# Expert tiles as one stream of steps in a two-layer mixer kernel: outputs through the bank ring, dW by batch, bias product ahead of dW, gathers spread out

## What was changed

The 40 tiles become 42 steps: step k runs the down product of tile k-2, then the up product of tile k. The table STEPS spreads them over ten chunks from the last of block 0 to the first of block 3, in one to four places within a chunk. Down products go tile by tile through the ring, where ScalarE copies them out, and no longer through bank 7. The dW products run batch by batch with the parity of the head innermost, and wait for both halves of eg. The product that adds the bias for the next keys is issued before dW for one parity and after it for the other. The gathers have a buffer for each of the four blocks, and their counts by chunk change, as do those of the scatters; the last block's routed rows are summed into the same accumulation as its output. The diff is cut to its core; the ring's and ScalarE's lists follow TensorE's order.

```diff
@@ -116,7 +116,7 @@
         xg = sb("xg", [P, 2, 4, D])
         xgT = sb("xgT", [P, 2, NB])
         ybuf = sb("ybuf", [P, 2, 4, D])
-        got = sb("got", [P, 2, 8, D])
+        got = sb("got", [P, NBLK, 8, D])
         acc = sb("acc", [P, TOK])
         b1t = sb("b1t", [P, QUADS * 4 * KC])
         pos = sb("pos", [P, 2 * NT], U32)
@@ -128,7 +128,7 @@
         w_init = sb("w_init", [P, QD])
         e_init = sb("e_init", [P, NH * HD])
         gg = sb("gg", [P, NH * HD])
-        gb = sb("gb", [P, NH * HD])
+        gb = got[:, 0].rearrange("p k d -> p (k d)")
 
 
         work = sb("work", [P, 12288])
...
+        TILES = 4 * QUADS
+        STEPS = {(0, 3): 5, (1, 0): 5, (1, 1): 2, (1, 2): 6, (1, 3): 5,
+                 (2, 0): 5, (2, 1): 2, (2, 2): 6, (2, 3): 5, (3, 0): 1}
+        assert sum(STEPS.values()) == TILES + 2
+
+        def steps_before(i, c):
+            return sum(n for at, n in STEPS.items() if at < (i, c))
+
+        def steps_of(i, c, a, z):
+            n, at = STEPS.get((i, c), 0), steps_before(i, c)
+            return range(at + min(a, n), at + min(z, n))
+
+        def ring_tiles(steps):
+            for k in steps:
+                if k == 0:
+                    ring.append((("qt", 0, 0), r_act))
+                if k >= 2:
+                    ring.append((("y", k - 2, 0), r_act))
+                if (k + 1) % 4 == 0 and k + 1 < TILES:
+                    ring.append((("qt", (k + 1) // 4, 0), r_act))
+                if k < TILES:
+                    ring.append((("mu", k, 0), r_act))
...
             if i == 0:
                 ring_shared(0)
-            if qs:
-                ring_quad(qs[0])
-                ring_tiles(qs[0], 0, 1, 2, 3)
+            ring_tiles(steps_of(i, 0, 3, 9))
             ring_pair("w", i, 0, r_dve)
 
             ring_pair("kt", i, 1, r_act)
             if i:
                 ring_pair("v", i - 1, 3, r_act)
+            ring_tiles(steps_of(i, 1, 0, 1))
             ring_each("q", i, r_act)
+            ring_tiles(steps_of(i, 1, 1, 9))
...
@@ -429,7 +441,7 @@
 
             def weights_in(k):
                 if k >= 3:
-                    sp.wait_ge(d_pe, k - 2)
+                    sp.wait_ge(r_pe, ring_no["y", k - 3, 0] + 1)
                 e = sp.value_load(tile_e[0:1, k:k + 1], min_val=0, max_val=EXP - 1)
                 sp.dma_start(wtile[:, k % 3, 0], a["mw1"][:, bass.ds(e, 1), :]).then_inc(w_ld[k % 3], 16)
                 sp.dma_start(wtile[:, k % 3, 1].rearrange("p (k d) -> p k d", d=D),
...
-                    if n in (0, 5):
-                        comb_of(1 if n == 0 else 2)
+                    if n in (3, 7):
+                        comb_of(1 if n == 3 else 2)
             comb_of(3)
             for i in range(NBLK):
...
@@ -542,16 +557,14 @@
                     if k == 0 and b == 0:
                         for n in range(2):
                             pool.wait_ge(y_st[n], QUADS // 2 * 16)
-                    if k == 0 and b >= 2:
-                        pool.wait_ge(f_pe, b - 1)
-                    pool.indirect_dma_start(got[:, b % 2, k, :], None, ys_dram, bass.IndirectOffsetOnAxis(
-                        ap=pos[:, at:at + 1], axis=0)).then_inc(g_ld[b % 2], 16)
-
-            def rows(i, count):
+                    pool.indirect_dma_start(got[:, b, k, :], None, ys_dram, bass.IndirectOffsetOnAxis(
+                        ap=pos[:, at:at + 1], axis=0)).then_inc(g_ld[b], 16)
+
+            def rows(i, c):
                 if i == 0:
-                    scatter_rows(min(count, 2 * NT - moved["out"]))
+                    scatter_rows((12, 12, 8, 0)[c])
                 if i == NBLK - 1:
-                    gather_rows(8)
+                    gather_rows((0, 12, 12, 8)[c])
 
             pool.wait_ge(ln_out.sem, ln_out.at(2 * NBLK - 1, 1))
             split_tokens(0)
@@ -561,11 +574,13 @@
                         pool.wait_ge(z_ve.sem, z_ve.at(i, 2 * c + p + 1))
                         pool.tensor_tensor(small[:, 16 + 8 * p:24 + 8 * p], small[:, 8 * p:8 * p + 8],
                                            small[:, 384:392], ALU.pow).then_inc(z_r.sem, 1)
-                    rows(i, 10)
+                    if c == NCH - 1:
+                        query_deviations(i, c - 1)
+                    rows(i, c)
                     if c == NCH - 2 and i + 1 < NBLK:
                         pool.wait_ge(r_pe, ring_no["t", i, (NCH - 1, 1)] + 1)
                         split_tokens(i + 1)
-                    if c or i:
+                    if c < NCH - 1 and (c or i):
                         query_deviations(*((i, c - 1) if c else (i - 1, NCH - 1)))
...
+            def tile_up(k):
+                n, t = divmod(k, 4)
+                pe.wait_ge(r_act, taken_no["qt", n, 0])
+                pe.wait_ge(w_ld[k % 3], 32 * (k // 3 + 1))
+                to = free("mu", k, 0)
+                for f in range(KC):
+                    mm = pe.matmul(to[:, f * P:(f + 1) * P], wtile[:, k % 3, 0, f * P:(f + 1) * P],
+                                   xgT[:, n % 2, t * P:(t + 1) * P], start=True, stop=True)
+                mm.then_inc(r_pe, 1)
+
+            def tile_down(k):
+                pe.wait_ge(r_act, taken_no["mu", k, 0])
+                to = free("y", k, 0)
+                for f in range(KC):
+                    mm = pe.matmul(to[:, 0:P], hidt[:, k % 2, f], wtile[:, k % 3, 1, f * P:(f + 1) * P],
+                                   start=(f == 0), stop=(f == KC - 1))
+                mm.then_inc(r_pe, 1)
+
+            def tiles(steps):
+                for k in steps:
+                    if k == 0:
+                        slots_turned(0)
+                    if k >= 2:
+                        tile_down(k - 2)
+                    if (k + 1) % 4 == 0 and k + 1 < TILES:
+                        slots_turned((k + 1) // 4)
+                    if k < TILES:
+                        tile_up(k)
...
             def through(to, x, w, i, c, done, first):
 
 
-                for p in range(2):
-                    if not first:
-                        pe.wait_ge(z_es.sem, z_es.at(i, 2 * c + p + 1) if done is q_pe else z_es.at(i, 2 * c + p - 1))
-                    pe.matmul(bank(to + p), mat(M_NEG), by_parity(e_init if first else esum, p), start=True, stop=False,
-                              skip_group_check=True)
                 if not first:
                     pe.wait_ge(r_dve, taken_no["w", i, (c if done is q_pe else c - 1, 1)])
                 for p in range(2):
@@ -776,58 +791,74 @@
                                            w(r, b, q), start=False, stop=True, skip_group_check=True)
                     mm.then_inc(done.sem, 1)
 
+            def key_bias(i, c, p):
+                if c:
+                    pe.wait_ge(z_es.sem, z_es.at(i, 2 * c + p - 1))
+                else:
+                    pe.wait_ge(z_xh.sem, z_xh.before(i, 2 * NCH))
+                pe.matmul(bank(p), mat(M_NEG), by_parity(esum if c else e_init, p), start=True, stop=False,
+                          skip_group_check=True)
+
             def keys_through(i, c):
                 if c:
                     through(0, xkT, lambda r, b, q: wst[r, b, q * HD:(q + 1) * HD], i, c, z_pe, False)
                 else:
                     pe.wait_ge(r_act, taken_no["k", i, NQ - 1])
...
                 pe.wait_ge(q_n.sem, q_n.at(i, 2 * c) if c else q_n.before(i, 2 * NCH))
                 if c == 0:
                     pe.wait_ge(r_act, taken_no["q", i, NQ - 1])
+                pe.wait_ge(z_es.sem, z_es.at(i, 2 * c + 2))
+                for p in range(2):
+                    pe.matmul(bank(2 + p), mat(M_NEG), by_parity(esum, p), start=True, stop=False,
+                              skip_group_check=True)
                 through(2, xqT, lambda r, b, q: wst[r, b, q * HD:(q + 1) * HD], i, c, q_pe, False)
 
             def updates(i, c):
                 pe.wait_ge(r_act, taken_no["kt", i, (c, 1)])
                 to = [free("w", i, (c, b)) for b in range(BPB)]
-                for p in range(2):
-                    pe.wait_ge(z_eg.sem, z_eg.at(i, 2 * c + p + 1))
-                    for b in range(BPB):
-                        for q in range(NQ):
+                pe.wait_ge(z_eg.sem, z_eg.at(i, 2 * c + 2))
+                for b in range(BPB):
+                    for q in range(NQ):
+                        for p in range(2):
                             r = slice(64 * b, 64 * b + 64)
                             nat = slice((2 * q + p) * HD, (2 * q + p + 1) * HD)
                             mm = pe.matmul(to[b][64 * p:64 * p + 64, q * HD:(q + 1) * HD],
                                            ktok[r, nat], eg[r, nat], start=True, stop=True,
                                            skip_group_check=True)
-                        if p:
-                            mm.then_inc(r_pe, 1)
+                    mm.then_inc(r_pe, 1)
...
+            def project_rest(i, a, z):
+                pe.wait_ge(r_act, taken_no["v", i, (z - 1, 1)])
```

(143 more changed lines are left out.)

52 lines of the change are left out of this document (15 added, 37 removed).

## What the kernel has to compute

```python
# TTT attention: 16 heads of 64, four chunks of K=64 tokens, one after another
def step(carry, inp):
    W, bb = carry
    xq_c, xk_c, xv_c = inp
    ...                                     # eta from a sigmoid
    Z1 = xk_c @ W + bb                      # "keys through"
    x_hat = (Z1 - mu) / std
    ...                                     # grad_x from x_hat, gamma, xv_c - xk_c
    dW = einsum('bhkc,bhkd->bhcd', eta * xk_c, grad_x)
    db = (eta * grad_x).sum(-2, keepdims=True)
    Wn, bn = (W - dW, bb - db)
    Zq = xq_c @ Wn + bn                     # "queries through"
    out = xq_c + g * ((Zq - mu2) / std2) + be
    return ((Wn, bn), out)
# MoE: 8 experts, top 2 of sigmoid scores, hidden 512
hdn = gelu(x @ w1[e] + b1[e]);  y = hdn @ w2[e] + b2[e]
routed = sum over the two experts of share * y;  plus a shared expert times 0.1
x = x + attention(xn) + routed + shared
```

## Where the time went without the edit

| | before |
|---|---|
| median of three runs | 839.37 us (836.91 to 851.84) |
| the profiled execution, its own time | 854.69 us |
| its span in the trace | 852.9 us |
| TensorE (PE) busy | 723.4 us, 85% |
| VectorE (DVE) busy | 417.9 us, 49% |
| ScalarE (ACT) busy | 313.4 us, 37% |
| GpSimd (POOL) busy | 219.9 us, 26% |
| mean granted TensorE clock | 0.904 of full speed |

### Its profile

How to read it: one execution, slowest core, us unless ns; L and a number is a source line. 1 busy time by engine, 2 the same in 40 slices (tenths; PEclk the granted TensorE clock), 3 DMA queues, 4 the chain that set the end, 5 groups by cost and what they waited for, 6 DMA issues and landing times.

```text
span 852.9 us, 13533 instructions
## 1 busy us (share of the span) xinstructions
PE 723.4 (85%) x5279; PEld 472.2 (55%) x5279; DVE 417.9 (49%) x835; ACT 313.4 (37%) x595; POOL 219.9 (26%) x166
## 2 busy tenths in 40 slices
PE   5879999999979698898897778898968699888567
PEld 3333443434547565675576666664766675565443
DVE  0461405032174988793745260816735428686620
ACT  4523434352354333243244344413443442342121
POOL 0560000000000768830320320111303125536520
PEclk8789899999877779799999999989999999998558
DMA  8800000000000020034003434030052400001100
GB/s 312 281 1 0 13 0 12 0 12 0 12 1 4 27 71 32 21 102 124 2 1 106 144 102 146 23 104 1 2 161 87 136 14 27 26 2 38 38 13 12
DMA packets 34284, 47.11 MB, mean 55 GB/s; under 512 B 3355, under 2 KB 19379, under 8 KB 33716
## 3 DMA queue, kind: packets, MB, share of 16 engines
q1 hardware_dynamic: 32180, 42.14, 15.2%
q0 software_dynamic: 2048, 4.20, 1.6%
HBM read 36.82 MB, written 9.50 MB: 54 GB/s over the span
## 4 chain that ended last, share of the span: by engine, by line
PE 71%; DVE 10%; ACT 8%; issue 7%; POOL 3%; DMA 1%; DVEq 0%; ACTq 0%; SPq 0%
PE ps L679 9%; PE ps L765 7%; PE ps L630 7%; PE ps L775 6%; PE ps L802 5%; PE ps L622 5%; PE ps L733 4%; PE ps L821 4%; PE ps L744 3%; ACT work L1043 3%; PE ps L704 2%; PE ps L816 2%; POOL got L547 2%; PE ps L613 2%; PE ps L614 2%
## 5 line engine op out<-in xcount | busy, mean ns | idle before, releaser
L521 POOL TENSOR_TENSOR small<-small 128x8 f32<-128x8 f32 x32 | 52.6, 1658 | 170.7 <-DVE small L1276 170.6
L562 POOL TENSOR_TENSOR small<-small 128x8 f32<-128x8 f32 x32 | 51.8, 1635 | 101.4 <-DVE small L1268 101.4
L733 PE MATMUL ps<-xgT,wtile 128*128 128x128 f32 x320 | 44.1, 284 | 33.3 <-issue 20.6
L802 PE MATMUL ps<-l 64*64 64x64 f32 x1024 | 62.1, 239 | 9.8 <-DVE l L1345 9.7
L513 POOL CAST xb_s<-xn 128x512 fp32r<-128x512 f32 x4 | 2.4, 611 | 261.8 <-DVE xn L1157 197.5
L802 PEld LDWEIGHTS ps<-l 64*64 64x64 f32 x1024 | 59.9, 151 | 14.7 <-issue 14.7
L1043 ACT ACTIVATE work<-ps,b1t 128x128 f32<-128x128 f32 x160 | 45.0, 372 | 59.1 <-PE ps L733 59.1
L775 PEld LDWEIGHTS ps<-wst,work 64*64 64x64 f32 x1792 | 51.3, 139 | 24.4 <-issue 22.2
L765 PE MATMUL ps<-l,mats 128*128 128x512 f32 x112 | 61.7, 679 | 2.9 <-issue 2.9
L1014 ACT ACTIVATE sq<-ps 128x512 f32<-128x512 f32 x32 | 19.2, 599 | 122.4 <-PE ps L775 122.3
L630 PE MATMUL ps<-work,l 128*128 128x512 f32 x128 | 57.8, 611 | 5.9 <-ACT work L961 5.9
(11 more groups left out here) (221 smaller groups left out, 1343.2 us busy)
## 6 DMA issues: line engine op xcount, KB each, us to landing
wtile<-in_mw SPq DMA_DIRECT2D x80, 256.0 KB, 3.0
xs_dram<-ybuf SPq DMA_DIRECT2D x1, 2560.0 KB, 20.1
xg<-xs_dram SPq DMA_DIRECT2D x10, 256.0 KB, 3.7
ys_dram<-ybuf SPq DMA_DIRECT2D x10, 256.0 KB, 4.6
l<-in_h SPq DMA_DIRECT2D x2, 1024.0 KB, 7.6
x_sb<-in_xT SPq DMA_DIRECT2D x1, 1024.0 KB, 5.0
x_dram<-x_sb SPq DMA_DIRECT2D x4, 256.0 KB, 2.4
acc<-x_dram SPq DMA_DIRECT2D x1, 1024.0 KB, 4.8
```

The lines of the kernel that those rows point to most:

```text
L521: pool.tensor_tensor(small[:, 240 + 8 * p:248 + 8 * p], small[:, 224 + 8 * p:232 + 8 * p], small[:, 384:392], ALU.pow).then_inc(q_r.sem, 1)
L562: pool.tensor_tensor(small[:, 16 + 8 * p:24 + 8 * p], small[:, 8 * p:8 * p + 8], small[:, 384:392], ALU.pow).then_inc(z_r.sem, 1)
L733: mm = pe.matmul(to[:, f * P:(f + 1) * P], wtile[:, k % 3, 0, f * P:(f + 1) * P], xgT[:, n % 2, t * P:(t + 1) * P], start=True, stop=True)
L802: mm = pe.matmul(to[b][64 * p:64 * p + 64, q * HD:(q + 1) * HD], ktok[r, nat], eg[r, nat], start=True, stop=True, skip_group_check=True)
```

## On the chip

Faster: a run takes 4.4% less time than it did.

| | before | after |
|---|---|---|
| median of ten runs | 850.61 us (836.91 to 854.8) | 809.52 us (802.33 to 817.06) |
| the profiled execution, its own time | 854.69 us | 811.79 us |
| its span in the trace | 852.9 us | 810.0 us |
| TensorE (PE) busy | 723.4 us | 707.2 us |
| VectorE (DVE) busy | 417.9 us | 417.0 us |

The change makes the kernel faster: the ratio after to before is 0.9555, 95% interval 0.9479 to 0.9632, and the medians lie 41.1 us apart. The ratios in this document compare only the faster executions of each kernel, those within about 1.5% of its fastest, while the medians take all of them, so here the ratio stands for 38 us and the medians for 41. The kernel before was run seven more times here, and its median rose from 839.37 to 850.61 us, so the gain and the end time have to be judged apart. TensorE is busy only 16 us less, so most of what was gained is idle time.

The account below looks back on a forecast made before the run. TensorE was taken to bound the middle, 372 to about 755 us, then a chain of waits through GpSimd. 839.4 - 16 (dW) - 8 (tiles) - 25 (tail) = 790 us, range 768 to 812 with 8 chances in 10.

Parts of the forecast that it names:

- dW: In 16 updates, the 64 dW passes drop from 3.40 to 1.91 us; 24 us less, of which 16 us stay.
- The bias product ahead of dW: Placed ahead of the dW products, it only fills a wait, below 1 us a section.
- Tiles: Expert tiles: about 40 us of waits in ten quads; 13 directly following steps still wait 27 us; 8 us gained.
- The tail: Late in the kernel, gathers run early and the last routed product leaves the end; about 25 us gained.
- the 10 us of gathers come off the chain twice: With a buffer for each block, gathers no longer precede the pow operations ending at 779.8 and 808.7 us.
- the end's own shortening: The last routed product with its addition and store no longer stands at the end; part of the 25 us.
- The way to the other side: First steps wait in block 0 for last scatters, weight waits at all 42 steps, over 80 us: 860 us; slower 0.02.

## Looking back

### Why the prediction was partly right and partly wrong

The main cause of the measured gain, 850.61 to 809.52 us, is that TensorE bounds the middle of the kernel, and that two parts of the change make it pass through there faster; a third part, the early gathers, shortens the end. With dW's column halves no longer alternating, all else as changed, the kernel took 831.96 us instead of 809.52. With the stream of steps replaced by the old quads it took 830.63 us. With the gathers put back it took 820.17 us. The three come to 22.4 + 21.1 + 10.7 = 54.2 us, more than the 41.1 us that the whole change gained. Each carries an uncertainty of some 10 us, so how far they overlap is open. The bias product ahead of dW, counted below 1 us a section, was not run alone.

- **The size of the gain.** The prediction was 790 us from 839.4 us, 49 us or 5.9%; measured were 41.1 us by the medians, 4.4% by the ratio. The end lies 19.5 us above the forecast: 11.2 us because the kernel before itself has a median of 850.6 us when run more often, and 8.3 us because less was gained. That the sum came so near is partly luck: the terms were 16, 8 and 25 us, and taken back one at a time the parts were worth 22.4, 21.1 and 10.7 us, so that too little for dW and the tiles made up for too much for the tail.
- **dW: right in mechanism, and fair in size.** The prediction took 1.5 us off each of 16 updates and let 16 of 24 us reach the end. The 64 passes went from 3.40 to 1.91 us, as forecast from the forward products (where the clock was low, from 5.96 to 3.32 us). In the kernel before, the new loop alone gained 14.0 us by the medians and 10 us by the ratio, since waits for VectorE grew by 8.2 us; inside the changed kernel the same order was worth 22.4 us. The two are not much further apart than their uncertainty. In the changed kernel the waits for VectorE do not grow when dW gets shorter, 22.9 us with the alternation and 26.9 us without it; that this is because the bias product stands in front of dW and other products fill the sections is argued, not shown. The Trainium skill says of smaller tiles of the array, on the page "TensorEngine Tiling (Array Packing)", section "Tiling Modes", that they operate independently and can load weights and multiply in parallel; the two orders of the same products in this kernel, 3.40 and 1.91 us, agree with it.
- **Tiles: right in mechanism, mis-sized.** The term was 8 us and measured 21.1 us. The prediction let 13 of the 42 steps, those directly behind another, wait 2.1 us, and added small new waits. In the trace ten waits for weights come to 21.8 us, and no down product waits at all, against 38.0 us of waits before. Two things were counted too high: some follow-on steps find their weights landed, and the small waits for ScalarE vanish, 17.4 us before and 0.7 us after, since each down product comes two tiles late. The waits for weights themselves did not shrink: 20.6 us before, 21.8 us after. With the 42 steps packed into the places of the quads the kernel took 839.25 us and up products waited 46.0 us, 40.5 us of it for weights, so the new form of the step pays only when it is spread.
- **The tail: the step that failed.** The prediction said that "the 10 us of gathers come off the chain twice", and with the end's own shortening counted 25 us. They came off once, and a little the other time. Late gathers make TensorE wait for the queries' deviations twice, 6.0 and 9.7 us. With early gathers the second wait is 2.0 us, so that 7.7 us came off. The first is still 3.75 us where TensorE comes there at the same clock, in the kernel with the old quads, so that only 2.3 us came off: the changed table puts twelve gathers into the chunk in front of that pow, and it still starts right behind the last of them. Together that is 10.0 us, and putting the gathers back cost 10.7 us by the medians (17 by the ratios, give or take 11). The rest of the 25 us was to come from the end. With the gathers late but the fourth block's rows summed early, it took 23.5 us from the first product of the last output to the end of the kernel, against 24.9 us in the kernel before: 1.4 us.
- **What the sum left out: the clock.** The mean granted clock fell from 0.904 to 0.882 between the two profiled executions, and the recorded executions of the changed kernel range from 801 us at 0.900 to 817 us at 0.881. In the last 91 us the clock was about 0.70, so products ran much of the time at 1.2 instead of 2.4 GHz. For the last stretch that is not new, it had 0.70 in the kernel before as well; but the section ahead of it fell from 0.87 to 0.68. With the three waits of block 3 filled by spare products the clock there rose to 0.91 and more, and the two stretches went from 29.8 and 61.4 us to 23.5 and 59.1 us in the profiled executions, but the kernel took 807.31 us, too near to 809.52 to call, and the kernel with the quads put back took 22.9 and 59.3 us there without any filling. The Trainium skill, on the page "TensorE: Matmul & The Clock Gate", section "What's actually happening", says that "the default state is throttled, and activity releases the throttle"; the run with the filled waits agrees, with 0.91 in the last stretch against 0.70 to 0.83 in the seven kernels without them.
- **The way to the other side.** Weight waits at all 42 steps were named as the danger. Waits came at ten, 21.8 us in all. The first step, in block 0, did not wait for the last scatters: its only wait was 0.69 us, for ScalarE's copy of the turned slots.

### What to carry to other kernels

Two products that use different halves of the array pay when they follow each other directly: reordering a loop took 1.49 us from every 3.40 us here, at no cost in instructions. When a prefetch is too short to hide a load, spread its consumers between other work: with the same three buffers the waits for tiles were 22.5 us spread and 46.0 us packed. And work taken from a helper engine in one place goes to another: before counting a delay as gone, look where the same operations stand afterwards, and what the waiting engine would wait for without them.

### What the runs showed of the hardware that was not expected

The length of the same section changed by almost a third with the granted clock. The third section of block 3, the same work in the same program order, took 22.9 us at 0.93 with the quads put back and 29.8 us at 0.68 in the changed kernel. It stood there at 1.00 up to one wait of 3.12 us and at 0.50 behind it, to the section's end; with late gathers the same wait stands in the same place, and the section's clock was 0.93.

The third section of block 0 got longer, although dW in it got shorter, 3.32 us after 5.96. Windows before and after:

```profile
328.80:353.60 24.80, 19.40 (x227) 14.21 (x225) 19.83 (x38) 5.74 (x10) 21.78 (x16) 0.79 0.08 28
```

```profile
323.10:351.00 27.90, 21.71 (x228) 14.21 (x224) 20.38 (x38) 5.85 (x10) 24.33 (x17) 0.69 0.18 55
```

GpSimd now issues 12 scatters instead of 10 between two of its pow operations, and the queries' transposes in that section wait 3.38 us instead of 1.82. Behind the longer wait the transposes took 1.97 us, before 1.10. The kernel before with the new dW alone, still with 10 scatters, waited 1.82 us and took 25.6 us at 0.80; all kernels with 12 scatters waited 3.4 to 5.0 us. The scatter count was not changed alone, so this cause is argued from the traces, not shown.
